# Seven-product down projection over four slices of a group, in a gated expert kernel

## The edit

Units 0 to 3 of groups 4 to 34 now go through the seven-product scheme, as two pairs of slices (`i` is 0 or 1). The products of both pairs are summed in the same bank, and the partial results are taken once, after the second pair. Down work runs three units behind. `hop` has 11 places instead of 7; `out_acc` is gone and its data lie in `work`, `split` and `stage`. A second set of sums of down weights is prepared per expert, so the preparation has 10 steps instead of 9 with other units. The split tokens of groups 1 to 3 are stored in seven pieces, in units 0 to 6.

```diff
-    LAG = 2
+    LAG = 3
-        return FIRST <= m // NF < END and m % NF < 2
+        return FIRST <= m // NF < END and m % NF < 4
...
-        hop = sb("hop", [P, 7, 2, TB], F32R)
+        hop = sb("hop", [P, 11, 2, TB], F32R)
-        out_acc = sb("out_acc", [P, 2, 2, K, TB])
...
+        PREP_LATER = ((-8, -8, -8), (-3, -3, -2), (0, 0, 0), (5, 5, 6), (7, 7, 7), (9, 9, 9), (13, 13, 14), (15, 15, 15),
+                      (17, 17, 17), (21, 21, 22))
...
-            return 1 if g <= COPIED else (2, 4)[t] if g == NG - 1 else (4, 6)[t]
+            return 2 if g <= COPIED else (3, 4)[t] if g == NG - 1 else (4, 7)[t]
...
+        PLAIN = ((0, 1), (2, 3), (5, 6), (4, 0), (7, 8), (2, 5), (4, 3), (7, 8))
+        CHAIN = ((0, 1, 2, 3, 4, 5, 6), (7, 8, 0, 1, 4, 9, 10))
...
@@ TensorE
-            def down_product(p, g):
+            def down_product(p, i, g):
...
+                if i == 0:
+                    if p in (1, 7):
+                        bank_wait(0, g)
+                    elif p == 5:
+                        bank_wait(1, g)
+                    elif p == 2:
+                        pe.wait_ge(p1_taken, j + 1)
+                    elif p == 6:
+                        pe.wait_ge(p15_added, j + 1)
+                    elif p == 3:
+                        pe.wait_ge(p156_taken, j + 1)
+                    elif p == 4:
+                        pe.wait_ge(p5_taken, j + 1)
...
+            SEVEN = ((((1, 0),), ((5, 0),), ((7, 0),)),
+                     (((1, 1),), ((5, 1),), ((2, 0),)),
+                     (((6, 0),), ((7, 1),), ((6, 1), (2, 1))),
+                     (((3, 0),), ((4, 0),), ((3, 1), (4, 1))))
...
@@ ScalarE
-            def store_x(g):
-                act.wait_ge(xlo_done, NX * (g + 1))
-                act.dma_start(x_scratch[g], xop[:, g % 2].rearrange("p o h n -> p (o h n)").bitcast(F32)).then_inc(x_stored[g % 2], 16)
+            def store_x(g, o):
+
+                if o == 0:
+                    act.wait_ge(xlo_done, NX * (g + 1))
+                act.dma_start(x_scratch[g][:, 2 * TB * o:2 * TB * (o + 1)],
+                              xop[:, g % 2, o].rearrange("p h n -> p (h n)").bitcast(F32)).then_inc(x_stored[g % 2], 16)
...
-                if third:
-                    round_operand(HT2, g)
-                if fourth:
-                    round_h(0, m)
-                if f == 1 and g > COPIED:
+                if chained and f in (2, 4):
+                    round_operand(HB22, i, g)
+                    round_operand(HT3, i, g)
+                if chained and f == 4:
+                    take_p1(g)
+                if f == 2 and g > COPIED:
                     copy_sums(0, g - 1)
...
+                    if chained and f == 5:
+                        take_p156(g)
+                    if chained and f == 6:
                         act.wait_ge(p5_taken, g - FIRST + 1)
                         nc.scalar.copy(C22, total[:]).then_inc(total_copied, 1)
...
@@ VectorE
+                if chained and f in (1, 3):
+                    if f == 3:
+                        rest_operand(HT4, 0, g)
+                    sum_h(HT1, i, g)
+                    rest_operand(HB11, i, g)
+                if chained and f in (2, 4):
+                    sum_h(HT3, i, g)
+                    sum_h(HT2, i, g)
+                    sum_h(HT4, i, g)
+                    rest_operand(HB21, i, g)
+                if chained and f == 5:
+                    rest_operand(HT2, 1, g)
+                    rest_operand(HB22, 1, g)
+                if chained and f == 6:
                     add_total(g)
                 add_u2(n)
...
+                if chained and f == 4:
                     add_p15(g)
...
+                    if chained and f == 5:
+                        rest_operand(HT4, 1, g)
                     multiply(1, n)
```

More of the change, by code:

```diff
@@ L111, in moe_program @@
         coef = sb("coef", [P, NE * BATCH])
-        gates = split[:, 0, :TB].bitcast(F32)
+        gates = total[:]
+        second = split[:].rearrange("p a b -> p (a b)")[:, :2 * K * TB].bitcast(F32)
+        first_tokens = (work[:], second.rearrange("p (t k n) -> p t k n", t=2, k=K))
+        last_sums = stage[:].rearrange("p a b -> p (a b)")[:, :2 * K * TB].rearrange("p (t k n) -> p t k n", t=2, k=K)
         one_minus = sb("one_minus", [P, BATCH])
@@ L208, in task @@
                 return 0, k
-            e, i = divmod(k - NF, NF + 1)
-            return e + 1, i - 1
+            e, i = divmod(k - NF, NF + 2)
+            return e + 1, i - 2
         def task_of(e, s):
-            return s if e == 0 else NF + (e - 1) * (NF + 1) + s + 1
-        NK = task_of(NE, -1)
+            return s if e == 0 else NF + (e - 1) * (NF + 2) + s + 2
+        NK = task_of(NE, -2)
         TOKENS = {B11: (0, 0), B21: (0, 1), B22: (1, 1)}
@@ L263, in prep_units @@
             base = (e - 1) * NP * NF + NF
-            return [base + r for r in (PREP_FIRST if e == 1 else PREP_LATER)[s + 1]]
+            return [base + r for r in (PREP_FIRST if e == 1 else PREP_LATER)[s + 2]]
         prepared = {}
@@ L325, in load_dn @@
                 if seven(m):
[L326 to L327 removed]
+                    sp.wait_ge(q_done[4], count(m // NF, 1))
                 else:
@@ L405, in _ @@
                     store_split(1, prepared["lo", n - 1])
-                m = n - 3
+                m = n - 4
                 if m >= 0 and m // NF % NP == NP - 1 and m // NF // NP + 1 < NE:
                     e = m // NF // NP + 1
-                    if m % NF == 2:
+                    if m % NF == 3:
                         load_ds(e)
-                        load_dn(e, 0)
-                        load_dn(e, 1)
-                    if m % NF >= 2:
+                        for i in range(3):
+                            load_dn(e, i)
+                    if m % NF >= 3:
                         load_dn(e, m % NF)
@@ L417, in _ @@
                     load_x(g + 1)
-                if n == NU - 2 * NF:
+                if n == NU - NF + 1:
+                    sp.wait_ge(wlo_dve, lo_dve(NK - 1))
                     for t in range(2):
                         sp.wait_ge(added[t], 16 * (NG - NP))
-                        sp.dma_start(out_acc[:, (NG - 1) % 2, t], out_dram[2 * NP - 2 + t]).then_inc(last_landed, 16)
+                        sp.dma_start(last_sums[:, t], out_dram[2 * NP - 2 + t]).then_inc(last_landed, 16)
             sp.wait_ge(last_first, 1)
-            sp.dma_start(out_dram[2 * NP - 2], out_acc[:, (NG - 1) % 2, 0]).then_inc(stored, 16)
+            sp.dma_start(out_dram[2 * NP - 2], work[:, 0]).then_inc(stored, 16)
             for d in range(K):
                 sp.wait_ge(last_acc, d + 1)
-                sp.dma_start(out_dram[2 * NP - 1][:, d], out_acc[:, (NG - 1) % 2, 1, d]).then_inc(stored, 16)
+                sp.dma_start(out_dram[2 * NP - 1][:, d], work[:, 1, d]).then_inc(stored, 16)
             for t in range(2):
@@ L457, in _ @@
                                w_scratch[e % 2 * NF + s, :, :, :NGU * P]).then_inc(gu_landed[n % 4], 16)
-            add_out(1, NG - 2)
+            for t in range(2):
+                add_out(t, NG - 2)
         @block.tensor
@@ L496, in down_wait @@
                     bank_wait(t, m // NF)
-                if m % NF == 2 and seven(m - 1) and t == 1:
+                if m % NF == 4 and seven(m - 1) and t == 1:
                     pe.wait_ge(total_copied, m // NF - FIRST + 1)
-            def down_product(p, g):
+            def down_product(p, i, g):
                 j = g - FIRST
                 o, a, raw = DOWN[p]
-                pe.wait_ge(olo_done[o], j + 1)
+                pe.wait_ge(olo_done[o], count(g, i))
                 if raw is None:
@@ L506, in down_product @@
                     pe.wait_ge(ds_landed, 16 * (g // NP))
-                    hi, lo = (ds_w[:, i, a * P:(a + 1) * P] for i in range(2))
+                    hi, lo = (ds_w[:, i, part, a * P:(a + 1) * P] for part in range(2))
                 else:
-                    s, b = raw
+                    s, b = 2 * i + raw[0], raw[1]
                     pe.wait_ge(dn_landed[s], 16 * (g // NP))
[L511 to L523, removed]
+                    hi, lo = (dn_w[:, s, part, (b - D1) * P:(b - D1 + 1) * P] for part in range(2))
@@ L524, in down_product @@
                 out = {1: C11, 2: C11, 3: C12, 4: C21, 5: C22, 6: C12, 7: C21}[p]
-                nc.tensor.matmul(out, hi, hop[:, o, 0], start=p in (1, 5, 7), stop=False, skip_group_check=True)
-                nc.tensor.matmul(out, lo, hop[:, o, 0], start=False, stop=False, skip_group_check=True)
-                nc.tensor.matmul(out, hi, hop[:, o, 1], start=False, stop=True,
+                place = hop[:, CHAIN[i][o]]
+                nc.tensor.matmul(out, hi, place[:, 0], start=p in (1, 5, 7) and i == 0, stop=False, skip_group_check=True)
@@ L528, in down_product @@
+                nc.tensor.matmul(out, lo, place[:, 0], start=False, stop=False, skip_group_check=True)
```

(200 more changed lines are left out.)

44 lines of the change are left out of this document (22 added, 22 removed).

## The program it belongs to

```python
# h: 64 x 64 tokens of width 256; Wg, Wu: 8 x 256 x 1024; Wd: 8 x 1024 x 256
g = jnp.einsum('bsd,edf->ebsf', h, Wg)
u = jnp.einsum('bsd,edf->ebsf', h, Wu)
expert_outs = jnp.einsum('ebsf,efd->ebsd', jax.nn.silu(g) * u, Wd)
expert_output = jnp.einsum('be,ebsd->bsd', gating_probs, expert_outs)
shared = jnp.einsum('bsf,fd->bsd', jax.nn.silu(h @ Sg) * (h @ Su), Sd)
return x + (1.0 - sg) * expert_output + sg * shared
```

## The kernel as it stood

| | before |
|---|---|
| three timed runs, median | 2161.16 us |
| the profiled execution, its own time | 2163.33 us |
| its span in the trace | 2161.5 us |
| granted TensorE clock, mean | 0.998 |
| TensorE busy | 2148.7 us, 99% |
| VectorE busy | 1588.4 us, 73% |
| ScalarE busy | 1356.3 us, 63% |
| chain that ended last: TensorE, DMA, VectorE | 97%, 1%, 1% |

### Its profile

The page is one execution under the profiler, slowest core; times in us unless marked ns, Lnnn a source line. Parts: engine busy times, 40 slices in busy tenths (PEclk is TensorE's granted clock), DMA queues, the critical chain, the costliest instruction groups (busy, mean ns, idle before and its releaser), DMA issues.

```text
span 2161.5 us, 29866 instructions
## 1 busy us (share of the span) xinstructions
PE 2148.7 (99%) x9435; PEld 1773.0 (82%) x9435; DVE 1588.4 (73%) x2669; ACT 1356.3 (63%) x2464; POOL 265.2 (12%) x354
## 2 busy tenths in 40 slices
PE   9999999999999999999999999999999999999999
PEld 7888788888888888888888888888888888888887
DVE  8877567776777767776777767776777677776666
ACT  6666466666666656665666666665666566666554
POOL 0111011111111111111111111111111111111110
PEclk9999999999999999999999999999999999999999
DMA  8987968887688967897788878895889778887643
GB/s 311 351 307 296 347 192 277 288 309 267 235 288 293 322 199 248 281 318 235 258 281 300 286 238 284 282 319 178 275 282 325 242 238 300 282 301 241 208 139 91
DMA packets 111852, 578.97 MB, mean 268 GB/s; under 512 B 11664, under 2 KB 28048, under 8 KB 106896
## 3 DMA queue, kind: packets, MB, share of 16 engines
q0 software_dynamic: 50400, 293.62, 43.9%
q1 hardware_dynamic: 60720, 271.90, 33.1%
q10 hardware_dynamic: 576, 11.53, 1.3%
HBM read 437.55 MB, written 145.75 MB: 270 GB/s over the span
## 4 chain that ended last, share of the span: by engine, by line
PE 97%; DMA 1%; DVE 1%; issue 0%; ACT 0%; DVEq 0%; ACTq 0%
PE gu_ps L466 21%; PE gu_ps L468 21%; PE gu_ps L467 21%; PE down_ps L477 9%; PE down_ps L478 9%; PE down_ps L479 9%; PE down_ps L525 2%; PE down_ps L527 2%; PE down_ps L526 2%; DMA w_scratch<-split 1%; DMA stage<-w 0%; DVE gu_w L803 0%; DVE stage L803 0%; DVE xop L803 0%; DVE hsum L803 0%
## 5 line engine op out<-in xcount | busy, mean ns | idle before, releaser
L466 PE MATMUL gu_ps<-xop,gu_w 128*128 128x512 f32 x2016 | 786.8, 390 | 6.8 <-ACT gu_ps L737 4.4
L468 PE MATMUL gu_ps<-xop,gu_w 128*128 128x512 f32 x2016 | 785.2, 389 | 0.0
L467 PE MATMUL gu_ps<-xop,gu_w 128*128 128x512 f32 x2016 | 785.2, 389 | 0.0
L949 DVE TENSOR_TENSOR u<-p_sb,gu_ps 128x512 f32<-128x512 f32 x288 | 197.7, 686 | 461.5 <-PE gu_ps L468 461.4
L963 DVE TENSOR_TENSOR h<-u,h 128x512 f32<-128x512 f32 x576 | 395.3, 689 | 79.9 <-ACT h L796 69.0
L466 PEld LDWEIGHTS gu_ps<-xop,gu_w 128*128 128x128 f32 x2016 | 378.9, 188 | 90.5 <-ACT gu_ps L737 5.3
L468 PEld LDWEIGHTS gu_ps<-xop,gu_w 128*128 128x128 f32 x2016 | 378.9, 188 | 78.9
L467 PEld LDWEIGHTS gu_ps<-xop,gu_w 128*128 128x128 f32 x2016 | 379.0, 188 | 78.3
L796 ACT ACTIVATE h<-gu_ps 128x512 f32<-128x512 f32 x288 | 172.1, 598 | 390.7 <-PE gu_ps L468 390.6
L456 POOL DMA_DIRECT2D gu_w<-w_scratch x280 | 203.0, 725 | 1719.3 <-PE gu_ps L468 1398.7
L803 DVE TENSOR_TENSOR hop<-h,hop 128x512 fp32r<-128x512 f32 x545 | 373.0, 685 | 0.7 <-ACT hop L658 0.7
(11 more groups left out here) (62 smaller groups left out, 1574.6 us busy)
## 6 DMA issues: line engine op xcount, KB each, us to landing
gu_w<-w_scratch POOLq DMA_DIRECT2D x280, 896.0 KB, 5.7
xop<-x_scratch SPq DMA_DIRECT2D x32, 3584.0 KB, 15.6
w_scratch<-split SPq DMA_DIRECT2D x128, 576.0 KB, 5.7
out<-work POOLq DMA_DIRECT2D x70, 512.0 KB, 5.8
stage<-w SPq DMA_DIRECT2D x72, 384.0 KB, 4.8
dn_w<-w_scratch SPq DMA_DIRECT2D x64, 256.0 KB, 6.9
x_scratch<-xop ACTq DMA_DIRECT2D x3, 3584.0 KB, 16.3
w_scratch<-gu_w SPq DMA_DIRECT2D x8, 896.0 KB, 9.7
```

The costliest lines, as they stand in the source:

```text
L466: nc.tensor.matmul(out, gu_w[:, s, 0, c], xop[:, x, b, 0], start=first, stop=False, skip_group_check=True)
L467: nc.tensor.matmul(out, gu_w[:, s, 1, c], xop[:, x, b, 0], start=False, stop=False, skip_group_check=True)
L468: return nc.tensor.matmul(out, gu_w[:, s, 0, c], xop[:, x, b, 1], start=False, stop=True, skip_group_check=True)
L949: nc.vector.tensor_tensor(u2[:], p7_sb[:], gu_ps[:, BY, :], ALU.add).then_inc(u2_done, 1)
```

## Expected

The prediction took TensorE to bound the kernel, one matmul every 0.228 us: 2161.2 - 21.2 (removed matmuls) + 15.5 (waits) - 4 (pause) = 2151.5 us. It predicted 2151 us, range 2136 to 2166.

## On the chip

New time over old: 1.0082, so slower.

The kernel with the change takes 2178.81 us (median of 4 runs, 2177.54 to 2181.06); the kernel before takes 2161.7 us beside it. The ratio is 1.0082 (95% interval 1.0069 to 1.0094): slower by 0.8%, 17 us, and outside the predicted range. The profiled execution is the one of 2177.54 us, with a span of 2175.7 us against 2161.5 before.

A forecast was written before the change was run, and what follows sets the result against it.

The forecast's parts named there:

- One product, three matmuls, less in each of 31 groups saves 21.2 us.: TensorE, whole kernel: 93 matmuls removed at 0.228 us each, 21.2 us less.
- TensorE waits in unit 6 for the second step of add_total: Unit 6, product 4: VectorE's step ends about 3.1 us into the unit, TensorE arrives at 2.7; wait about 0.5 us.
- TensorE waits in unit 4 for take_p1: Unit 4, product 2 of the first pair: take_p1 ends after about 2.6 us, TensorE arrives after 2.5; wait about 0.2 us.
- There are these two places.: Within a unit, TensorE now waits in two places, unit 4 and unit 6, together maybe 0.7 us a group, 22 us.
- My slots may be off by that much, so I take 0.5 us: Waits in units 4 and 6: 0.5 us a group taken instead of 0.7, so 15.5 us instead of 22.
- The term of the waits: TensorE's waits in units 4 and 6 over 31 groups: 15.5 us added, at 0.5 us a group.
- The store in pieces gives back 4 us of a pause of 6.6 us at the start.: Group 3: storing tokens in pieces spreads DMA traffic and recovers 4 us of some 6.6 us lost in the pause.
- The strongest way to the other side: Units 4 and 6 wait about 1.0 us a group (31 us), group 3's pause stays: 2171 us; slower by over 0.2%: 0.14.

## Looking back

### Why the prediction was wrong

The main cause of the measured outcome: in each of 31 groups the change lets TensorE reach a product, in three places, before another engine has ended the step that the product waits for. The three pauses come to 1.15 us a group, 35.6 us, and eat the 21.2 us that the removed matmuls save. With the three steps put in better places, and the arithmetic unchanged, the kernel took 2140.02 us (ratio to the kernel before 0.9901, 0.9885 to 0.9918), 38.8 us less than with them where the change has them (2178.81 us).

- *One product, three matmuls, less in each of 31 groups saves 21.2 us.* Right. 93 matmuls are gone, and without the pauses the kernel is 22 us faster than before.
- *TensorE waits in unit 6 for the second step of add_total (VectorE's two sums of partial results), about 0.5 us.* Right in place and cause, too small. VectorE did start its independent steps 0.60 us apart, as reckoned (the rows read for it hold only the dependent pair, 0.72 us apart). Its last step ended 3.1 us into the unit as reckoned, 0.4 us behind TensorE's slot at 2.7; 0.61 us were lost, since the load of the weights started 0.12 us behind the end of that step and the matmul after the first came 0.31 us later instead of 0.227. Moving that product one place later alone took 19.5 us off (2159.31 us), against 31 x 0.61 = 18.9.
- *TensorE waits in unit 4 for take_p1 (ScalarE's copy of the first partial result), about 0.2 us.* Right in place, too small: 0.29 us measured. The two times that it was read from, 2.6 and 2.5 us, are only 0.1 us apart. But it wasn't worth 0.29 us by itself: with take_p1 moved forward the kernel took 2176.51 us, only 2.3 us less, as the wait in unit 6 grew from 0.61 to 0.87 us. With the scaling of the sums also taken out of VectorE's gapless stretch it took 2169.84 us, and the wait was 0.61 us again.
- *There are these two places.* This is the first step that failed. A third, 0.25 us at the third gate or up product of unit 4, was not seen: ScalarE rounds HB21, an operand of the down products, in unit 3 ahead of the second silu and is idle for 1.77 us until VectorE's multiply is done. Unit 3 now has ten products. In unit 1, which has eleven, the same cast keeps ScalarE idle for the same 1.77 us, silu and copy come as late behind it (1043.41 and 1044.08), and the matmul that needs the copy starts on time, 1.83 us after silu's start; in unit 4 its slot is 1.16 us after that start, one product sooner. With this cast moved to unit 4 alone the kernel took 2169.34 us, 9.5 us less. The Trainium skill, in "PSUM — Partial Sum Buffer", section "Engine vs sequencer instructions", says that the "ScalarE/VectorE/GpSimdE queues are strict FIFO". The trace agrees: silu, whose input was ready, starts behind the cast, at 1058.39, and 0.68 us later the copy that TensorE needs.
- *"My slots may be off by that much, so I take 0.5 us".* The term of the waits, 15.5 us, is the one that failed in size; 35.6 us were measured. Of the 20.1 us between them 7.8 are the place that was not seen (31 x 0.25), 6.2 are what the two places that were seen measured above 0.7 us (0.90, 31 x 0.20), and 6.2 are the reduction from 0.7 to 0.5 us for caution, which nothing in the rows called for. The errors did not lie on both sides: here the late load and the place that was not looked at both made the sum longer. The right size alone turns the forecast of 2151.5 us into 2171.6.
- *The store in pieces gives back 4 us of a pause of 6.6 us at the start.* Mis-sized. The pause at 228 us went, another of 2.8 us came at 145 us, and late starts in the first 240 us fell from 14.4 to 12.4 us in the profiled runs, 2.0 us for the 4 that were counted on. In both kernels ScalarE stood in front of the same cast of prepared weights, for 6.14 us before and 4.34 us after. In the traces of the kernels with only product 4 and with only take_p1 moved, that pause was 4.8 us long, so this term is not a sure gain at all. That the smaller pieces brought what gain there was is not shown: no run had the store put back.
- *The strongest way to the other side: both waits in full or longer, about 1.0 us a group, and the pause stays, 2171 us.* This came nearest, and in part by luck: the two waits were 0.90 us and the third, unseen one made it 1.15, while most of what the pause cost stayed, at another place. It was held for the unlikely case.

Of the 17 us, the spans of the profiled runs hold 14.2, and their starts explain as much within 0.1: -21.2 for the removed matmuls, 37.3 of late starts from 240 us on, of which 35.6 are the three pauses, and -2.0 ahead of that. The other 3 us lie between runs of the same kernel and were not traced: the profiled run before, of 2163.33 us, was 1.6 us above the median, and the one after, of 2177.54 us, 1.3 below it.

### What to carry to other kernels

When the bounding engine runs without a gap, count for each moved step how long before or after its consumer's slot it ends, on every unit of the pattern and in particular on those that got shorter; a step that ends 0.1 us late costs in every repetition (here the copy that ended 0.09 us behind the slot cost 0.25 us in each of 31 groups), and an average load of 80% on the helper engine says nothing about it. Give a chain of two or more helper steps a slot more than it seems to need: here one swap of two products in TensorE's list was worth 19.5 us. And test such fixes together, since pauses in series hide one another: the one ahead of product 2 gave 2.3 us when removed alone.

### What the runs showed of the hardware

A short wait of TensorE costs more than its idle column says. After one, the first matmul was shown for 0.47 or 0.50 us instead of 0.39, and the next started 0.31 or 0.34 us behind it instead of 0.227; the pauses of 0.25 and 0.29 us did not show as idle time at all, and the one of 0.61 us as 0.37.

The clock did not react to them: with three such pauses a group the granted clock was 1.00 in the middle of the run.

Longer pauses early in the run had no single outcome. In the kernel before, a pause of 4.6 us at 228 us was followed by a stretch at a granted clock of 0.50, which is 1.2 GHz, with 9 matmuls in 4 us. In the kernel with product 4 one place later, a pause of 4.8 us was followed by this (columns as in the row of the middle of the run):
```profile
148.00:152.00 4.00, 1.57 (x4) 1.28 (x5) 0.69 (x1) 2.29 (x4) 0.00 (x0) 0.62 0.85 348
152.00:156.00 4.00, 4.00 (x12) 3.09 (x11) 0.05 (x1) 2.71 (x5) 0.00 (x0) 0.53 0.03 13
156.00:160.00 4.00, 4.00 (x19) 3.31 (x18) 4.00 (x6) 1.17 (x2) 1.03 (x2) 1.00 0.12 48
```
Twelve matmuls in 4 us instead of some 18, and then full speed again. The pause of 2.8 us at 145 us in the kernel after left the clock at 1.00, as did one of 2.9 us in the kernel with `take_p1` and the scaling moved. But in the kernel with all three steps moved a pause of 2.7 us, at the same place and no longer, was followed by a slow stretch:
```profile
148.00:152.00 4.00, 4.00 (x12) 3.12 (x11) 0.47 (x1) 2.69 (x5) 0.00 (x0) 0.57 0.67 276
```
The same came behind a pause of 2.6 us in the kernel with the cast HB21 moved (a clock of 0.71 and 0.86 in the two windows of 4 us from 148 us on). So the length of a pause did not tell here whether the clock would fall.
